# First chunk in three column pieces, inputs laid out by partition, w1 rounded between groups, and the last batch's sums stationary

## What was changed

Chunk 0 is handled as three pieces of 128, 128 and 256 columns: each has its own loads, its seven products z, its seven matmuls and its split of o0. The first piece runs ahead of group 0, the others behind the groups of slots 9 and 19. Layer 0 of chunk 1 follows in slots 22 to 36. The host lays out the shifted rows, the replicated rows, w0, w1 and w2 by partition, so that one transfer replaces several; w0's unused places come as zeros from the host, and GpSimd no longer clears them. The parts of w1 are loaded on SyncE's queue behind the first piece; ScalarE and VectorE round them between the groups of batch 0 (GpSimd still takes parts 1 and 3). For the last 8 batches layer 2 has the sums gs as the stationary operand and w2 as the moving one, VectorE adds the bias in one instruction, and the result goes to an output of its own, which the host puts in its place.

```diff
+TAIL = BATCHES[-1] * GB
+FIRST = ((0, 1), (1, 2), (2, BPC))
+STAGES = [(0, 128 * a, 128 * e) for a, e in FIRST] + [(c, 0, CH) for c in range(1, NCH)]
+LEAD = len(FIRST) - 1
...
+PE_FIRST = {(a - 1) * NQ + 9: st for st, (a, e) in enumerate(FIRST) if a}
+DVE_FIRST = {(a - 1) * NQ + 8: st for st, (a, e) in enumerate(FIRST) if a}
+FIRST_END = FIRST[-1][0] * NQ + 2
+DVE_SECOND = {FIRST_END + t: t for t in range(NT)}
+PE_SECOND = {FIRST_END + 2 + 2 * t: t for t in range(NT)}
+SPLIT_FIRST = {a * NQ: st for st, (a, e) in enumerate(FIRST) if a}
...
+ACT_WEIGHTS = {1: (1,), 3: (2,), 5: (3,), 7: (4,)}
+DVE_WEIGHTS = {0: (0,), 4: (2,), 7: (4,)}
...
+STARTS = {c * BPC + a // 128: st for st, (c, a, e) in enumerate(STAGES)}
...
+            def load_pairs(st):
+
+                c, a, e = STAGES[st]
+                cols = slice(c * CH + a, c * CH + e)
                 if c >= 2:
-                    sp.wait_ge(z_ready, (c - 1) * NT)
-                for r in range(REP):
-                    sp.dma_start(xa[F * r:F * r + F, c % 2, :], xr[0:F, c * CH:(c + 1) * CH]).then_inc(xa_in[c % 2], 16)
-
-            def load_shifts(c, t):
-                if c:
-                    sp.wait_ge(z_ready, (c - 1) * NT + t + 1)
-                for r in range(rows_of(t) // F):
-                    k = REP * t + r
-                    sp.dma_start(xs[F * r:F * r + F, t, :], xr[k:k + F, c * CH:(c + 1) * CH]).then_inc(xs_in[t], 16)
+                    sp.wait_ge(z_ready, (st - 1) * NT)
+                if c == 0:
+                    p = rows_of(NT - 1)
+                    sp.dma_start(xa[:, 0, a:e], xq[:, cols]).then_inc(first_in[st], 16)
+                    sp.dma_start(xs[:, 0:NT - 1, a:e], xp[:, 0:NT - 1, cols]).then_inc(first_in[st], 16)
+                    sp.dma_start(xs[0:p, NT - 1, a:e], xp[0:p, NT - 1, cols]).then_inc(first_in[st], 16)
+                    return
+                sp.dma_start(xa[:, c % 2, :], xq[:, cols]).then_inc(xa_in[c % 2], 16)
+                for t in range(NT):
+                    p = rows_of(t)
+                    sp.wait_ge(z_ready, (st - 1) * NT + t + 1)
+                    sp.dma_start(xs[0:p, t, :], xp[0:p, t, cols]).then_inc(xs_in[t], 16)
...
-            load_xa(0)
-            for t in range(NT):
-                load_shifts(0, t)
-            with nc.allow_non_contiguous_dma(reason="short bias columns"):
-                for k, b in enumerate((b0, b1, b2)):
-                    sp.dma_start(bias[:, k:k + 1], b.rearrange("(s a) -> s a", a=1)).then_inc(bias_in, 16)
-            sp.dma_start(b1row[:, :], b1.rearrange("(a s) -> a s", a=1).broadcast_to([128, S])).then_inc(b1_in, 16)
-            sp.dma_start(xn[:, 0:BPC, :], xt[:, 0:BPC, :]).then_inc(xn_in[0], 16)
-            load_xa(1)
-            for t in range(NT):
-                load_shifts(1, t)
-            sp.dma_start(xn[:, BPC:NB, :], xt[:, BPC:NB, :]).then_inc(xn_in[1], 16)
+            load_pairs(0)
+            for q in range(NW):
+                at = w1_part(q)
+                sp.dma_start(w1raw[:, at, :], w1[:, at, :]).then_inc(w1_in[q], 16)
+            load_pairs(1)
+            load_pairs(2)
...
+            load_pairs(LEAD + 1)
+            sp.dma_start(xn[:, BPC:NB, :], xt[:, BPC:NB, :]).then_inc(xn_in[1], 16)
             load_diagonal(1)
-            sp.dma_start(w2s[:, :, :], w2.rearrange("(i j) s -> j i s", j=128)).then_inc(w2_in, 16)
+            sp.dma_start(w2s[:, :, :], w2[:, :, :]).then_inc(w2_in, 16)
             for c in range(2, NCH):
-                load_xa(c)
-                for t in range(NT):
-                    load_shifts(c, t)
+                load_pairs(LEAD + c)
...
+            sp.wait_ge(tail_ready, 1)
+            sp.dma_start(tail[:, :], y2t[:, :]).then_inc(y2_stored, 16)
...
-            pool.memset(w0b, 0.0).then_inc(zeroed, 1)
...
-            act.wait_ge(zeroed, 1)
-            for w, dst in ((w0[0], w0s), (w0[1], w0b)):
-                for r in range(REP):
-                    k = r if r or dst is w0s else REP
-                    act.dma_start(dst[F * r:F * r + F, k // REP:k // REP + len(range(k, SHIFTS, REP)), :],
-                                  w[:, k:SHIFTS:REP, :]).then_inc(w0_in, 16)
-            for q in range(NW):
-                at = w1_part(q)
-                act.dma_start(w1raw[:, at, :], w1[128 * at.start:128 * at.stop, :].rearrange("(i j) s -> j i s", j=128))\
-                   .then_inc(w1_in[q], 16)
-
-            def split_o0(c):
-
-                act.wait_ge(z_used, (c + 1) * NT)
-                act.activation(o0h[:, c % 2, :], o0_p[:, :], ACT.Identity, bias=bias[:, 0:1]).then_inc(o0h_ready, 1)
+            for k, dst in enumerate((w0s, w0b)):
+                act.dma_start(dst[:, 0:NT, :], w0[k]).then_inc(w0_in, 16)
+            with nc.allow_non_contiguous_dma(reason="short bias columns"):
+                for k, b in enumerate((b0, b1, b2)):
+                    act.dma_start(bias[:, k:k + 1], b.rearrange("(s a) -> s a", a=1)).then_inc(bias_in, 16)
+            act.dma_start(xn[:, 0:BPC, :], xt[:, 0:BPC, :]).then_inc(xn_in[0], 16)
+            act.dma_start(b1row[:, :], b1.rearrange("(a s) -> a s", a=1).broadcast_to([128, S])).then_inc(b1_in, 16)
+
+            def high_weights(q):
+
+                act.wait_ge(w1_in[q], 16)
+                act.activation(w1h[:, w1_part(q), :], w1raw[:, w1_part(q), :], ACT.Copy).then_inc(w1h_ready, 1)
+
+            def split_o0(st):
+
+                c, a, e = STAGES[st]
+                act.wait_ge(z_used, (st + 1) * NT)
+                act.activation(o0h[:, c % 2, a:e], o0_p[:, a:e], ACT.Identity, bias=bias[:, 0:1]).then_inc(o0h_ready, 1)
...
+            high_weights(0)
+            act.wait_ge(bias_in, 48)
+            split_o0(0)
...
+                    if c == 0 and slot in SPLIT_FIRST:
+                        split_o0(SPLIT_FIRST[slot])
+                    if slot in ACT_WEIGHTS and c == 0:
+                        for k in ACT_WEIGHTS[slot]:
+                            high_weights(k)
...
+            def make_pairs(st, t):
+
+                u, p = st * NT + t, rows_of(t)
+                c, a, e = STAGES[st]
+                if c:
+                    dve.wait_ge(xs_in[t], 16 * c)
+                if c and t == 0:
+                    dve.wait_ge(xa_in[c % 2], (c + 1) // 2 * 16)
+                if c == 0 and t == 0:
+                    dve.wait_ge(first_in[st], 48)
                 if u >= ZR:
                     dve.wait_ge(z_used, u - ZR + 1)
-                dve.tensor_tensor(z[0:p, u % ZR, :], xs[0:p, t, :], xa[0:p, c % 2, :], ALU.mult).then_inc(z_ready, 1)
-
-            def split_low(c):
-
-                dve.wait_ge(o0h_ready, c + 1)
-                dve.scalar_tensor_tensor(out=o0l[:, c % 2, :], in0=o0_p[:, :], scalar=bias[:, 0:1],
-                                         in1=o0h[:, c % 2, :].bitcast(f32), op0=ALU.add, op1=ALU.subtract)\
+                dve.tensor_tensor(z[0:p, u % ZR, 0:e - a], xs[0:p, t, a:e], xa[0:p, c % 2, a:e], ALU.mult)\
+                   .then_inc(z_ready, 1)
...
-            low_weights(dve, 0)
             dve.wait_ge(bias_in, 48)
             split_low(0)
-            for q in (2, 4):
-                low_weights(dve, q)
...
+                    if c == 0:
+                        if slot in DVE_WEIGHTS:
+                            for k in DVE_WEIGHTS[slot]:
+                                low_weights(dve, k)
+                        if slot in DVE_FIRST:
+                            for t in range(NT):
+                                make_pairs(DVE_FIRST[slot], t)
+                        if slot in SPLIT_FIRST:
+                            split_low(SPLIT_FIRST[slot])
+                        if slot in DVE_SECOND:
+                            make_pairs(LEAD + 1, DVE_SECOND[slot])
+                    elif slot in DVE_PAIRS and c + 1 < NCH:
+                        make_pairs(LEAD + c + 1, DVE_PAIRS[slot])
+                    if slot == DVE_O0 and c + 1 < NCH:
+                        split_low(LEAD + c + 1)
...
+            dve.wait_ge(b2_in, 16)
+            dve.wait_ge(y2_summed, len(ENDS))
+            dve.scalar_tensor_tensor(out=y2t[:, :], in0=b2row[:, :], scalar=float(D), in1=y2_p[0:TAIL, 0:S],
+                                     op0=ALU.mult, op1=ALU.add).then_inc(tail_ready, 1)
...
+                pe.matmul(o0_p[:, a:e], w0s[0:p, t, :], z[0:p, u % ZR, 0:e - a], start=(t == 0), stop=(t == NT - 1))\
...
+                if q == 0 and b in STARTS:
+                    pe.wait_ge(o0h_ready, STARTS[b] + 1)
+                    pe.wait_ge(o0l_ready, STARTS[b] + 1)
...
+                    if c == 0 and slot in PE_SECOND:
+                        layer0(LEAD + 1, PE_SECOND[slot])
+                    elif c and slot in PE_PAIRS and c + 1 < NCH:
+                        layer0(LEAD + c + 1, PE_PAIRS[slot])
...
+                    if c == 0 and slot in PE_FIRST:
+                        for t in range(NT):
+                            layer0(PE_FIRST[slot], t)
...
```

(130 more changed lines are left out.)

## What the kernel has to compute

```python
F0, D = 39, 16                       # fields, embedding size; x is (1024, 39, 16)
fields = [39, 128, 128]
xk = x
for idx in range(3):
    w = weights[idx].reshape(39, fields[idx], 128)
    out = jnp.einsum('bid,bjd,ijs->bsd', x, xk, w) + biases[idx][None, :, None]
    outs.append(out)
    xk = out
return jnp.sum(jnp.concatenate(outs[1:], axis=1), axis=-1)      # (1024, 256)
```

## Baseline

| what | value |
|---|---|
| time, median of 3 | 1282.3 us (1281.54 to 1282.68) |
| the profiled execution: its time / its span | 1280.59 us / 1278.8 us |
| granted TensorE clock, mean of the span | 0.986 |
| TensorE matmul busy | 1230.5 us (96%) |
| VectorE busy | 981.1 us (77%) |
| ScalarE busy | 659.9 us (52%) |
| GpSimd busy | 811.9 us (63%) |
| TensorE's share of the chain that ended last | 95% |

### Profiler output for the unedited kernel

The page is one execution under the profiler, slowest core; times in us unless marked ns, Lnnn a source line. Parts: engine busy times, 40 slices in busy tenths (PEclk is TensorE's granted clock), DMA queues, the critical chain, the costliest instruction groups (busy, mean ns, idle before and its releaser), DMA issues.

```text
span 1278.8 us, 19202 instructions
## 1 busy us (share of the span) xinstructions
PE 1230.5 (96%) x4856; PEld 911.5 (71%) x4856; DVE 981.1 (77%) x3206; ACT 659.9 (52%) x2218; POOL 811.9 (63%) x777
## 2 busy tenths in 40 slices
PE   2699999999999999999999999999999999999997
PEld 1477777777777777777777777777777777777777
DVE  2688888888887388888888887388888888887482
ACT  1455555555555255555555555255555555554361
POOL 1477666767676267666776776267766676766272
PEclk9899999999999999999999999999999999999996
DMA  9711222221111111122222111111122222210000
GB/s 217 216 38 39 59 61 61 62 61 56 45 39 47 53 51 36 53 60 61 61 61 61 49 49 38 53 54 38 39 59 61 60 62 61 56 53 21 6 1 2
DMA packets 70094, 72.19 MB, mean 56 GB/s; under 512 B 32366, under 2 KB 39903, under 8 KB 69855
## 3 DMA queue, kind: packets, MB, share of 16 engines
q1 hardware_dynamic: 63312, 67.63, 19.2%
q10 hardware_dynamic: 6671, 3.34, 1.3%
HBM read 69.86 MB, written 1.05 MB: 55 GB/s over the span
## 4 chain that ended last, share of the span: by engine, by line
PE 95%; DMA 2%; ACTq 1%; issue 1%; POOL 0%; ACT 0%; DVE 0%; POOLq 0%; DVEq 0%
PE p L410 23%; PE p L411 23%; PE p L412 23%; PE o_p L387 15%; PE y_p L437 6%; PE g_p L424 5%; DMA gs<-w 2%; ACTq L252 1%; ACTq L248 0%; POOL su L230 0%; ACT tm L269 0%; ACT w1h L291 0%; POOL tm L217 0%; DVE acc L349 0%; POOL hs L236 0%
## 5 line engine op out<-in xcount | busy, mean ns | idle before, releaser
L349 DVE SCALAR_TENSOR_TENSOR acc<-p,xn,acc 128x128 f32<-128x128 f32 x2688 | 740.7, 340 | 198.2 <-PE p L412 196.7
L269 ACT ACTIVATE tm<-p,xn 128x128 f32<-128x128 f32 x2048 | 584.4, 368 | 529.1 <-PE p L412 479.0
L410 PE MATMUL p<-w1h,o0h 128*128 128x512 f32 (+1 forms) x1280 | 625.9, 489 | 26.8 <-DVE o0l L331 13.8
L411 PE MATMUL p<-w1l,o0h 128*128 128x512 f32 (+1 forms) x1280 | 499.8, 390 | 0.0
L412 PE MATMUL p<-w1h,o0l 128*128 128x512 f32 (+1 forms) x1280 | 499.6, 390 | 0.0
L230 POOL TENSOR_TENSOR su<-su,tm 128x512 f32<-128x512 f32 x256 | 342.6, 1338 | 242.5 <-ACT tm L269 242.4
L410 PEld LDWEIGHTS p<-w1h,o0h 128*128 128x128 f32 x1280 | 241.4, 189 | 140.9 <-issue 63.4
L411 PEld LDWEIGHTS p<-w1l,o0h 128*128 128x128 f32 x1280 | 242.3, 189 | 99.0 <-issue 52.2
L412 PEld LDWEIGHTS p<-w1h,o0l 128*128 128x128 f32 x1280 | 241.4, 189 | 52.8
L226 POOL TENSOR_TENSOR su<-tm 128x512 f32<-128x512 f32 x128 | 185.0, 1445 | 131.5 <-ACT tm L269 131.1
L387 PE MATMUL o_p<-z,w0s 117*128 117x512 f32 (+1 forms) x448 | 230.8, 598 | 14.3 <-DVE z L326 14.3
(11 more groups left out here) (17 smaller groups left out, 131.3 us busy)
## 6 DMA issues: line engine op xcount, KB each, us to landing
xs<-xr SPq DMA_DIRECT2D x640, 78.0 KB
xa<-xr SPq DMA_DIRECT2D x96, 78.0 KB
xd<-xt SPq DMA_DIRECT2D x256, 9.8 KB, 1.7
xn<-xt SPq DMA_DIRECT2D x1, 2418.0 KB, 16.4
gs<-w ACTq DMA_DIRECT2D x4, 512.0 KB, 22.9
out<-gs SPq DMA_DIRECT2D x3, 160.0 KB, 2.0
out<-y SPq DMA_DIRECT2D x3, 160.0 KB, 2.0
gs<-w ACTq DMA_DIRECT2D x1, 448.0 KB, 23.8
```

Source lines behind the costliest of these rows:

```text
L269: mul = act.activation(tm[:, k, S * j:S * j + S], p_p[g % RING][:, S * j:S * j + S], ACT.Copy, scale=xn[:, b, i:i + 1])
L349: dve.scalar_tensor_tensor(out=dst, in0=src, scalar=xn[:, b, i:i + 1], in1=dst if n else b1row[:, :], op0=ALU.mult, op1=ALU.add)\
L410: pe.matmul(dst, high, wh, start=True, stop=False)
L411: pe.matmul(dst, high, wl, start=False, stop=False)
```

## Measured

New time over old: 0.9878, so faster.

The changed kernel takes 1266.1 us (median; 1264.79 to 1266.72) against 1281.92 us for the kernel before in the same comparison: a ratio of 0.9878, with a 95% interval of 0.9861 to 0.9895.

The account below looks back on a forecast made before the run. The prediction took TensorE to bound the kernel almost everywhere. From 1282.3 us it subtracted 15.5 for the start and 7 for the end, giving about 1260 us, range 1251 to 1269.

Parts of the forecast that it names:

- The end: about 3 us at half clock, then 0.11 us a pass, 10.0 us; a gain of 7.: Last sum's 78 passes: 128 moving columns raise the clock, 3.2 + 6.8 = 10.0 us instead of 16.91.
- The forecast's reason: Last sum: weight loads that outlast short matmuls would explain why the clock stays at 0.50; no separate size.
- Group 0 at about 16 instead of 37 us, 21 us sooner.: Start: fewer shifted rows ahead of w1, w0 in two transfers, one w1 part needed; group 0 starts 21 us sooner.
- 5 to 6 us given back.: Batch 0: w1 rounding, and later pieces' small products alternating with VectorE plus split waits, cost 5 to 6 us.
- The forecast's gain of 22.5 us: Whole kernel: predicted gains of 15.5 us at the start and 7 us at the end.
- Rounding w1 moves into batch 0, which VectorE and ScalarE then pace.: Batch 0: w1 rounding there lets VectorE and ScalarE set the pace; part of the 5 to 6 us given back.
- If the clock stays down, the total is near 1267.: Last sum: alternative case where the clock does not rise, so the end gains nothing; total near 1267 us.
- The pieces and the late load of chunk 1 stall TensorE by more than the 21 us won: Start: strongest slower case, with the last sum's weight loads still counting in full; about 1286 us, slower given 0.03.

## Afterwards

### Why the prediction was right in its range and too hopeful in its sum

**Main cause.** The changed kernel is 15.8 us faster, 1266.1 against 1281.92 us, for two reasons of about equal size. At the start, the transfers of w1 stand ahead of the second chunk's rows and the 2.4 MB of xn instead of running beside them: the kernel before, with these transfers alone put ahead, took 1269.99 us, 11.7 us less. At the end, the last sum moves 128 columns a pass instead of 64, and TensorE's clock rises from half to full within it. With the last sum alone put back the changed kernel took 1273.88 us. So the end is worth 7.8 us of time and the start 7.4, against 1281.24 us of the kernel before in that comparison; the traces of the two kernels put 5.8 us to the end and 8.6 to the start. That w1's place is what the changed kernel's start gains by is concluded from the run on the kernel before; no run put w1 back in the changed kernel.

**"The end: about 3 us at half clock, then 0.11 us a pass, 10.0 us; a gain of 7."** Right for the passes: the 78 took 10.17 us instead of 16.91, the clock 0.50 at first, 0.78 between 1254 and 1256 us and 1.00 from there. From the last g_sum to the end the gain is 5.8 us and not 7, because the clock had already fallen at that g_sum (1.45 instead of 0.84 us) and what follows the passes took 0.3 us longer. That the moving length does it and not the smaller weight tile is shown: with w2 stationary in 128 columns as before and 128 columns moving, twice the work of before, the passes took 10.42 us and the kernel 1266.65. Nor is it the clock at which the sum begins: the changed kernel came to it at 0.50 and rose, the kernel before came from a mean of 0.71 between 1258 and 1260 us and stayed at 0.50. The forecast's reason, that loads which outlast short matmuls keep the clock down, fits these runs but is not shown by them. The Trainium skill ("TensorE: Matmul & The Clock Gate", section "What's actually happening") says that the gate follows how busy TensorE has been. The busy time of the rows does not bear this out here: in the kernel before, matmuls and loads ran without a gap to the end of the sum, and the clock stayed at 0.50 for all 16.91 us. The measurement decides, and why the clock stayed down is open.

**"Group 0 at about 16 instead of 37 us, 21 us sooner."** Right: 15.12 us, 21.9 sooner.

**"5 to 6 us given back."** This is the term that was mis-sized: 13.4 us were given back, from a lead of 21.9 us at group 0 to 8.6 from the third g_sum on. So the start gained 8.6 us and not 15.5. The forecast's gain of 22.5 us was 8.5 more than the 14.0 between the two traces; 6.9 of them are this term, 1.2 the end, and the rest lies between.

Most of the 13.4 us go with the pieces. With chunk 0 whole again the changed kernel took 51.1 us from group 0 to the fourth g_sum, against 63.0 with the pieces, 11.9 us less; the kernel before took 49.6. Two things in the traces make up 10.6 of the 11.9. First, the layer-0 matmuls of the two later pieces, which in the kernel before lay ahead of group 0, now take TensorE's time behind it, and the forecast did not count them: 14 passes of 128 and 14 of 256 columns, at 0.43 us for 512 columns an estimated 1.5 + 3.0 = 4.5 us. Second, the seven alternating products in each piece took about 3 us longer than their matmuls (4.5 us from 31.39 to 35.90 for 1.5 of work; 6.1 us from 45.1 to 51.17 for 3.0), which alone is the 5 to 6 us of the forecast. The roundings of w1 made TensorE wait 1.70, 1.34 and 2.88 us in batch 0, 5.9 together, but the kernel before waited 5.5 us in the same batch for the last part of w1, so they gave back little of the lead.

**"Rounding w1 moves into batch 0, which VectorE and ScalarE then pace."** Right in the effect, wrong in the word pace if it means load: between group 0 and the first g_sum VectorE was busy in 16.3 and ScalarE in 10.3 of 28.0 us. With ScalarE's roundings of three parts put ahead of its first group and the other roundings two to four slots sooner, the same work took 1261.29 us, 4.8 us less, and the last rounding ended at 20.5 instead of 27.7 us. In the changed kernel the last three of ScalarE's roundings stood behind a group's result, which stood behind TensorE, which stood behind the rounding before.

**What the forecast credited for the early start.** It named a quarter of the rows ahead of w1, two transfers of w0 and one part of w1 for group 0, and not the second chunk's rows and xn, which now come behind w1. The start of group 0 was not what counted. In the kernel before, moving the split of o0 forward brought group 0 from 37.05 to 29.37 us and left the time the same (1281.36 us, ratio 0.9986 to 1.0013): the last part of w1, rounded at 43 us, held TensorE all the same. Moving the transfers of w1 ahead of the second chunk's rows, onto SyncE's queue, took 1269.99 us: w1 landed in 7.1 instead of 23.8 us from its issue, its last part was rounded at 24.6 instead of 43.1, and the fourth g_sum came 12.2 us sooner. And with chunk 0 whole again the changed kernel took 1267.59 us, though group 0 then started at 28.19 instead of 15.12 us: the three pieces are worth about 1.5 us, which the intervals do not tell from nothing. The changed kernel, with its pieces and its roundings between groups, is 3.6 us later at the fourth g_sum than the kernel with the moved transfers alone.

The run that moved w1's transfers changed both their place and their queue, from ScalarE's to SyncE's. The Trainium skill ("DMA: Bandwidth & Descriptors", section "Queues, rings and completion order") says that a DMA engine takes turns between the queues it has work for. The landing time of 23.8 us beside SyncE's rows, against 7.1 us ahead of the later ones, agrees with sharing. The issue instructions differ too: one took 4.9 us in the median on ScalarE's queue and 1.6 on SyncE's. How much is the queue and how much the place was not tried. Nor was it tried what the layout by partition gives by itself.

**"If the clock stays down, the total is near 1267."** The measured 1266.1 us lies beside this figure by chance. The clock rose as forecast, and the start fell short by about as much as a clock that stays down would have cost; the time alone would have spoken for the wrong one of the two.

**"The pieces and the late load of chunk 1 stall TensorE by more than the 21 us won", 1286 us.** The mechanism was real, 13.4 us of it, but it did not reach 21. No sum led to the 1286.

### What to carry to other kernels

Count a head start at the milepost behind which both kernels have the same work left, not at the first instruction that comes sooner: work moved behind the start still takes the bounding engine's time, here an estimated 4.5 us, and a later arrival can take back much of the rest. Before rearranging the computing of a start, ask which transfer lands last and what is under way beside it; moving five transfers gave 11.7 us, and three column pieces next to nothing. A rounding of weights or other one-time preparation belongs in an engine's order where its data land, ahead of work that waits for the engine it feeds.

### What the runs showed of the hardware

Passes that load 128 float32 weight columns and move 64 left the granted clock at 0.50 for all of 16.91 us, in three kernels; in the kernel before, matmul and load rows were busy for 14.44 and 14.25 of the last 17 us, of which the sum fills 14.45. With 128 columns moving over the same loads the clock was 0.51 at 1252 to 1254 us and 1.00 from 1254 us, and twice the work took 10.42 us. Where the clock was 1.00, both forms of the last sum with 128 moving columns made 20 or 21 passes in 2 us, with 64 stationary columns and with 128; so over 128 moving columns a load of 128 columns cost no more than one of 64. Five parts of w1, 2.5 MB, landed 15.2 to 27.0 us after their issue on ScalarE's queue beside SyncE's stream of rows, and 4.7 to 7.3 us after it on SyncE's queue ahead of the second chunk's rows.
